# Out-projection in fp32 from a weight scaled in place, and a second LayerNorm by token halves

**Profiler page.** One profiled execution on the slowest core, in us unless ns is written; L12 is line 12 of the kernel. 1 busy time (PEld: TensorE's weight loads), 2 busy tenths in 40 slices (PEclk: granted clock), 3 DMA queues, 4 the chain that ended last, 5 costly groups with the idle time before them and its releaser, 6 DMA issues. The chain is left out here.

```text
span 370.8 us, 5982 instructions; the slowest of 8 cores (365.6 to 370.8 us)
## 1 busy us (share of the span) xinstructions
PE 326.7 (88%) x2136; PEld 261.5 (71%) x2136; DVE 254.5 (69%) x465; ACT 192.3 (52%) x363; POOL 119.1 (32%) x171
## 2 busy tenths in 40 slices
PE   1558799999999999999999988964977899999994
PEld 1448677777777867778988864442753899999993
DVE  2468986889979986799598538987627265444424
ACT  2465275457654286336642487532636575556631
POOL 4356432301231122303122414312013266555530
PEclk9959899999999999999899999998899899999999
DMA  6993302032000057000800134000898457552201
GB/s 176 300 313 111 114 5 27 0 114 57 1 2 0 0 145 196 0 3 0 110 6 0 24 93 150 8 3 3 216 325 311 141 170 230 174 190 63 58 0 57
DMA packets 21157, 36.11 MB, mean 97 GB/s; under 512 B 4488, under 2 KB 6280, under 8 KB 20616
## 3 DMA queue, kind: packets, MB, share of 16 engines
q1 hardware_dynamic: 19016, 34.42, 30.2%
q0 software_dynamic: 2112, 1.31, 2.8%
HBM read 32.12 MB, written 4.92 MB: 100 GB/s over the span
## 5 line engine op out<-in xcount | busy, mean ns | idle before, releaser
L1032 PE MATMUL pj<-xt_hi,w_hi 128*128 128x512 f32 (+4 forms) x208 | 82.8, 398 | 11.0 <-ACT dt_heads L643 6.6
L1034 PE MATMUL pj<-xt_hi,w_lo 128*128 128x512 f32 (+4 forms) x208 | 74.2, 357 | 0.0
L1033 PE MATMUL pj<-xt_lo,w_hi 128*128 128x512 f32 (+4 forms) x208 | 74.0, 356 | 0.0
L605 ACT ACTIVATE raw<-pj 128x512 f32<-128x512 f32 (+1 forms) x46 | 23.4, 509 | 67.6 <-PE pj L1034 67.5
L1032 PEld LDWEIGHTS pj<-xt_hi,w_hi 128*128 128x128 f32 (+1 forms) x208 | 41.0, 197 | 20.0 <-POOL w_lo L457 10.9
L1033 PEld LDWEIGHTS pj<-xt_lo,w_hi 128*128 128x128 f32 (+1 forms) x208 | 41.1, 197 | 8.1 <-issue 3.5
L793 DVE SCALAR_TENSOR_TENSOR even_blocks<-raw,scan_vectors,even_blocks 128x256 f32<-128x256 f32 (+1 forms) x84 | 44.0, 586 | 1.7 <-ACT even_blocks L606 1.6
L1034 PEld LDWEIGHTS pj<-xt_hi,w_lo 128*128 128x128 f32 (+1 forms) x208 | 40.7, 196 | 5.8
L793 DVE SCALAR_TENSOR_TENSOR odd_blocks<-raw,scan_vectors,odd_blocks 128x512 f32<-128x512 f32 x54 | 38.3, 770 | 0.1
L1632 PE MATMUL gu_ps<-xt_hi,gu_w_hi 128*128 128x256 f32 x128 | 36.3, 283 | 0.9 <-DVE xt_lo L1549 0.9
L1634 PE MATMUL gu_ps<-xt_hi,gu_w_lo 128*128 128x256 f32 x128 | 36.2, 283 | 0.0
(11 more groups left out here) (226 smaller groups left out, 701.6 us busy)
## 6 DMA issues: line engine op xcount, KB each, us to landing
gu_w_raw<-in_w_gate SPq DMA_DIRECT2D x16, 256.0 KB, 3.7
gu_w_raw<-in_w_up SPq DMA_DIRECT2D x16, 256.0 KB, 4.8
dn_w_raw<-rotated_dram SPq DMA_DIRECT2D x16, 256.0 KB, 2.8
u_tiles<-in_u SPq DMA_DIRECT2D x3, 1024.0 KB, 9.8
odd_blocks<-in_w_in SPq DMA_DIRECT2D x10, 256.0 KB, 10.4
odd_blocks<-in_w_out SPq DMA_DIRECT2D x2, 1024.0 KB, 8.6
odd_blocks<-in_w_down SPq DMA_DIRECT2D x8, 256.0 KB, 7.8
rotated_dram<-odd_blocks SPq DMA_DIRECT2D x8, 256.0 KB, 2.8
```

The source lines that it names most:

```text
L605: nc.scalar.activation(raw[:, ci % NSL, HALO:HALO + size], src[:, 0:size], ACT.Copy)
L1032: nc.tensor.matmul(dst, w_hi[:, n, k, 0:m], hi[:, k], start=(k == 0), stop=False)
L1033: nc.tensor.matmul(dst, w_hi[:, n, k, 0:m], lo[:, k], start=False, stop=False)
L1034: ins = nc.tensor.matmul(dst, w_lo[:, n, k, 0:m], hi[:, k], start=False, stop=(k == KD - 1))
```

**Timings so far.**

| | before |
|---|---|
| median of 3 runs (lowest to highest) | 371.29 us (370.32 to 382.95) |
| the profiled execution | 372.64 us, span of its slowest core 370.8 us |
| spans of the 8 cores | 365.6 to 370.8 us |
| busy share PE / DVE / ACT / POOL | 88% / 69% / 52% / 32% |
| second phase | starts at 259.3 us; gate/up begins at 293.2 us |

**Task.**

```python
yg = y * silu(z)                                   # y: scan output, 1024 channels
yn = yg * rsqrt(mean(yg * yg, -1) + 1e-5) * norm_weight
x = x + yn @ out_proj_w.T                          # 1024 -> 512
h = layernorm(x)
h = fwht(h * SU_ug) / 64
a = silu(h @ W_gate.T * ws_gate) * (h @ W_up.T * ws_up)   # 512 -> 2048
x = x + (fwht(a * SU_dp) / 64) @ W_down.T * ws_down       # 2048 -> 512
```

**Change tried.** w_out stays in fp32 and is scaled in place by the norm weight (ScalarE, during the chunks); its parts and those of the gated y are gone. The out-projection is one fp32 matmul for each tile and token half. The mean square of the first token half is made at the end of the first phase, that of the second half between the out-projection's matmuls. Late tiles of w_down and the residual are loaded during the first phase into memory of their own or memory that has come free (the last two tiles of w_down at the start of the second phase). The second LayerNorm and the token transposes go by token halves, with the late rotations between them; VectorE takes two of the rotated tiles, ScalarE six. FIRST_OUT is 0, so `first_out` issues nothing. Cut to its core:

```diff
+SCAN_LATE, FIRST_OUT, LATE_BY_VECTOR, LATE_SECOND = 4, 0, 2, 6
...
+        late_mem = sb("late_tiles", [P, SCAN_LATE, DM])
+        ms, g_rs = sb("mean_sq", [P, OT]), sb("gate_rs", [P, OT])
+        first_half = outer.enter_context(nc.psum_tensor("first_half", [P, DM], F32))
...
+            sp.wait_ge(z_done, TI)
+            sp.wait_ge(csp_ready, 1)
+            sp.wait_ge(dtt_ps, NBK)
+            for n in range(SCAN_LATE):
+                sp.dma_start(late_mem[:, n, :], wd[:, EARLY + n, :]).then_inc(late_in[0], 16)
+            sp.wait_ge(o_st_ps, NCH - 1)
+            for i in range(2):
+                sp.dma_start(spare[:, TI + i, :], wd[:, EARLY + SCAN_LATE + i, :]).then_inc(late_in[1], 16)
+            sp.wait_ge(yd_done, GRP * NCH)
+            sp.dma_start(x1[:], a["u"][TOK0[NBK]:].rearrange("(t p) d -> p t d", p=P)).then_inc(residual_in, 16)
...
+            pool.wait_ge(first_rs, 1)
+            nc.gpsimd.tensor_scalar(ms[:, 0:1], ms[:, 0:1], EPS, None, ALU.add).then_inc(first_rs, 1)
+            pool.wait_ge(first_rs, 2)
+            nc.gpsimd.tensor_tensor(g_rs[:, 0:1], ms[:, 0:1], neg_half[:, 0:1], ALU.pow).then_inc(first_rs, 1)
+            pool.wait_ge(first_rs, 3)
...
-                    act.wait_ge(proj_ps, PI0[NBK + 1])
-                    nc.scalar.activation(flat(w_hi[:, out_slot(t)]), o_raw[:, t, :], ACT.Copy).then_inc(o_hi, 1)
+                    act.wait_ge(fv_in, 16)
+                    nc.scalar.activation(o_raw[:, t, :], o_raw[:, t, :], ACT.Copy, scale=nw[:, t:t + 1]).then_inc(o_scaled, 1)
                 o_split += O_SHARE[j]
-            act.wait_ge(o_hi, TI)
+            act.wait_ge(y_fin, NCH // 2)
+            act.wait_ge(yd_done, GRP * (NCH - 1))
+            nc.scalar.activation(first_sq, y[:, :, 0:P], ACT.Square).then_inc(first_squared, 1)
+            act.wait_ge(first_summed, 1)
+            nc.scalar.activation(ms[:, 0:1], pj[1][:, 0:1], ACT.Copy, scale=1.0 / DI).then_inc(first_rs, 1)
...
-                if j:
-                    for t in range(o_split, o_split + O_SHARE[j - 1]):
-                        dve.wait_ge(o_hi, t + 1)
-                        nc.vector.tensor_tensor(flat(w_lo[:, out_slot(t)]), o_raw[:, t, :], flat(r32(w_hi[:, out_slot(t)])), ALU.subtract)\
-                            .then_inc(o_lo, 1)
-                    o_split += O_SHARE[j - 1]
...
+            def first_sums():
+                pe.wait_ge(first_squared, 1)
+                for t in range(TI):
+                    ins = nc.tensor.matmul(pj[1][:, 0:1], first_sq[:, t, :], ones[:, 0:1], start=(t == 0), stop=(t == TI - 1))
+                ins.then_inc(first_summed, 1)
...
-            sp.dma_start(x1[:], a["u"][TOK0[NBK]:].rearrange("(t p) d -> p t d", p=P)).then_inc(residual_and_late_in, 16)
             wd, ro = (w.rearrange("(p b) c -> p b c", b=NI) for w in (w_down, rotd))
-            for e in range(2):
+            for n in range(SCAN_LATE + 2, LATE):
+                sp.dma_start(late[n], wd[:, EARLY + n, :]).then_inc(late_in[n // 2 - 1], 16)
+            for e in range(GU_RAW):
                 load_gu(sp, e)
             for n in range(LATE):
-                sp.dma_start(spare[:, n, :], wd[:, EARLY + n, :]).then_inc(residual_and_late_in, 16)
-            for e in range(2, GU_RAW):
-                load_gu(sp, e)
-            sp.wait_ge(residual_and_late_in, 16 * (1 + LATE))
-            for n in range(LATE):
-                sp.wait_ge(late_done, n + 1)
-                sp.dma_start(ro[:, EARLY + n, :], spare[:, n, :]).then_inc(stored, 16)
+                late_out(sp, n + 1)
+                sp.dma_start(ro[:, EARLY + n, :], late[n]).then_inc(stored, 16)
...
-            def square_and_high(t):
-                if t >= YR:
-                    act.wait_ge(out_done, t - YR + 1)
-                nc.scalar.activation(yg_hi[:, t % YR, :], y[:, t, :], ACT.Copy, scale=nw[:, t:t + 1]).then_inc(hi_done, 1)
-                if t >= YR:
-                    act.wait_ge(sq_summed, t - YR + 1)
-                nc.scalar.activation(sq[:, t % YR, :], y[:, t, :], ACT.Square).then_inc(squared, 1)
-            for t in range(TI):
-                square_and_high(t)
+            def high_tokens(i):
+                act.wait_ge(xnt_ps, i + 1)
+                for k in range(KD):
+                    c0 = k % 2 * P
+                    nc.scalar.activation(f_hi[:, k, i * P:(i + 1) * P], tok_ps[i][k // 2][:, c0:c0 + P], ACT.Copy,
+                                         scale=su_ug[:, k:k + 1]).then_inc(xt_hi_done, 1)
+            def take_late(n):
+                act.wait_ge(late_ps, n + 1)
+                nc.scalar.activation(late[n], dn_ps[n % 2][:], ACT.Copy).then_inc(late_done, 1)
+            for h in range(2):
+                tiles = slice(h * HALF, (h + 1) * HALF)
+                nc.scalar.activation(sq[:, tiles, :], y[:, tiles, P:2 * P], ACT.Square).then_inc(squared, 1)
             act.wait_ge(norm_ps, 1)
-            nc.scalar.activation(ms[:], n_ps[:, 0:OT], ACT.Copy, scale=1.0 / DI).then_inc(ms_done, 1)
+            nc.scalar.activation(ms[:, 1:2], n_ps[:, 1:2], ACT.Copy, scale=1.0 / DI).then_inc(ms_done, 1)
+            high_tokens(0)
             high_weights(0)
-            high_weights(1)
-            for n in range(LATE):
-                act.wait_ge(late_ps, n + 1)
-                nc.scalar.activation(spare[:, n, :], gu_ps[n % 2][:], ACT.Copy).then_inc(late_done, 1)
-            for k in range(KD):
-                act.wait_ge(xnt_ps, k // 2 + 1)
-                nc.scalar.activation(f_hi[:, k, :], xt_ps[k // 2][:, k % 2 * OWN:(k % 2 + 1) * OWN], ACT.Copy,
-                                     scale=su_ug[:, k:k + 1]).then_inc(xt_hi_done, 1)
+            for n in range(LATE_BY_VECTOR, LATE_SECOND):
+                take_late(n)
+            high_tokens(1)
+            for n in range(LATE_SECOND, LATE):
+                take_late(n)
             for o in range(KD):
                 act.wait_ge(xh_ps, o + 1)
                 nc.scalar.activation(xh_hi[:, o, :], hr_ps[o % 2][:, 0:OWN], ACT.Copy).then_inc(xh_hi_done, 1)
+                if o == 1:
+                    high_weights(1)
             high_weights(2)
...
-            def low_and_sum(t):
-                dve.wait_ge(hi_done, t + 1)
-                if t >= YR:
-                    dve.wait_ge(out_done, t - YR + 1)
-                nc.vector.scalar_tensor_tensor(yg_lo[:, t % YR, :], y[:, t, :], nw[:, t:t + 1], r32(yg_hi[:, t % YR, :]),
-                                               ALU.mult, ALU.subtract).then_inc(lo_done, 1)
-                dve.wait_ge(squared, t + 1)
-                if t == 0:
-                    nc.vector.tensor_copy(sqa[:], sq[:, 0, :]).then_inc(sq_summed, 1)
-                else:
-                    dve.wait_ge(sq_summed, t)
-                    nc.vector.tensor_tensor(sqa[:], sqa[:], sq[:, t % YR, :], ALU.add).then_inc(sq_summed, 1)
-            for t in range(TI):
-                low_and_sum(t)
-                if t == TI - 2:
-                    nc.vector.tensor_copy(had[:], had32[:]).then_inc(consts_set, 1)
-                    nc.vector.tensor_scalar(had_neg[:], had32[:], -1.0, None, ALU.mult).then_inc(consts_set, 1)
-                    nc.vector.tensor_scalar(s_gate, s_gate, float(DM) ** -0.5, None, ALU.mult).then_inc(consts_set, 1)
-                    nc.vector.scalar_tensor_tensor(s_up, s_up, float(DM) ** -0.5, su_dp, ALU.mult, ALU.mult).then_inc(consts_set, 1)
-                    chain.inc(nc.vector.tensor_scalar(wsc, wsc, float(INTER) ** -0.5, None, ALU.mult))
-            dve.wait_ge(out_done, TI)
-            dve.wait_ge(g_rs_done, 1)
-            dve.wait_ge(residual_and_late_in, 16 * (1 + LATE))
-            for i in range(OT):
+            nc.vector.tensor_copy(had[:], had32[:]).then_inc(consts_set, 1)
+            nc.vector.tensor_scalar(had_neg[:], had32[:], -1.0, None, ALU.mult).then_inc(consts_set, 1)
+            nc.vector.tensor_scalar(s_gate, s_gate, float(DM) ** -0.5, None, ALU.mult).then_inc(consts_set, 1)
+            nc.vector.scalar_tensor_tensor(s_up, s_up, float(DM) ** -0.5, su_dp, ALU.mult, ALU.mult).then_inc(consts_set, 1)
+            chain.inc(nc.vector.tensor_scalar(wsc, wsc, float(INTER) ** -0.5, None, ALU.mult))
+            scaled = chain.n
+            dve.wait_ge(residual_in, 16)
+            def residual(i):
+                dve.wait_ge(out_done, i + 1)
+                if i:
+                    dve.wait_ge(g_rs_done, 1)
                 nc.vector.scalar_tensor_tensor(x1[:, i, :], o_ps[i][:], g_rs[:, i:i + 1], x1[:, i, :], ALU.mult, ALU.add)\
                     .then_inc(x1_done, 1)
-            for i in range(OT):
                 dve.wait_ge(x1_done, i + 1)
-                chain.inc(nc.vector.bn_stats(stats[:, i, :], x1[:, i, :]))
-            for i in range(OT):
-                chain.wait(dve, OT - 1 - i)
+                chain.link(dve, nc.vector.bn_stats(stats[:, i, :], x1[:, i, :]))
```

(172 more changed lines are left out.)

5 lines of the change are left out of this document (removed).

**Forecast.** VectorE in the last scan chunks, then TensorE waiting for late w_down tiles until 276.04 and rotating them, were taken to set the pace. Savings and added stages summed to +0.3 us, rounded to none: 371.0 us, from 366.5 to 375.0.

**Outcome.** Slower: a run takes 3.4% more time than it did.

| | before | after |
|---|---|---|
| median of the first comparison, four executions each (lowest to highest) | 376.08 us (370.32 to 382.95) | 384.52 us (382.95 to 409.84) |
| ratio to before | | 1.034, 95% interval 1.0281 to 1.0398 |
| the profiled execution, its slowest span | 372.64 us, 370.8 us | 382.95 us, 381.2 us |
| the same two kernels in three later comparisons (on chips 12, 1 and 0), medians | 372.84, 372.54, 373.01 us | 370.62, 370.98, 370.33 us |
| their ratios and intervals | | 0.993 (0.9905 to 0.9953), 0.997 (0.9944 to 0.9995), 0.994 (0.9915 to 0.9961) |

The account below looks back on a forecast made before the run.

Parts of the forecast that it names:

- the remaining 77.6 us stay: Everything behind the transform, gate/up and down to the end, was to keep its 77.6 us.
- strongest way to the other side: Rotations hide the second LayerNorm, out-projection at full clock, transform in 4.7 us: 5 us less, about 366; faster by over 2%: 8%.
- no change that matters: Whole kernel: gains and losses nearly cancel, 371.0 us; 87% for within 2%.
- The subtractions on the path: Last scan chunks: two of three 1.89 us shares of low-part subtractions lie on the path; removing them gives about 3.2 us.
- The new tail: End of first phase: eight one-column fp32 matmuls (1.7 to about 3 us), then ScalarE and GpSimd about 1.4; phase ends 0.3 earlier.
- The out-projection: Second phase: sixteen fp32 matmuls at 0.93 us, 14.9 us, plus 1.7 of sums and about 1 of low clock; rotations from 276.9.
- Rotations and tokens: After the out-projection: 8.5 us of TensorE, held up about 1.5 us by ScalarE's copies, ending at 287.
- The transform: Before gate/up: 4.7 us at full clock instead of 6.5, plus about 2 us waiting behind a weight copy and a subtraction.
- +0.3 us: Whole kernel: the stated sum of all gains and losses, rounded to none.

Follow-up runs that it names:

- the last comparison: The unaltered change against the kernel before, a fourth time, in more rounds on chip 0: 370.33 us, ratio 0.994.
- the second comparison: The unaltered change against the kernel before, on chip 12: 370.62 us, ratio 0.993.

**Why the prediction was wrong.**

**The measured outcome.** The kernel was forecast at 371.0 us, between 366.5 and 375.0, and took 384.52 us in the measured comparison. The main cause is the granted clock: in that comparison's profile six of eight cores fell to 0.81 during the out-projection and, apart from stretches at half clock, stayed there to the end. The step that failed is "the remaining 77.6 us stay": on a core at 0.81 (core 5) gate/up and down took 87.5 us, on a core left at full clock (core 1) 76.9. That is 10.6 of the 16.9 us between these two cores; 5.8 more come between the start of the out-projection and gate/up (39.5 against 33.7 us). The limited cores take 11 to 19 us longer than the other two (378.6 to 381.2 us against 362.7 and 367.3). The prediction had no such case at all; its strongest way to the other side was a faster one, and it gave 5% to slower by over 2%.

**Whether the change caused it.** Not shown, and the runs speak against its being enough. The same program ran 21 times in three later comparisons, each on a chip of its own, with no limited core, and its medians were 370.3 to 371.0 us, 0.3% to 0.7% under the kernel before. The kernel before itself had limited cores in 3 of 56 executions there. The fp32 out-projection put alone into the kernel before, with TensorE busy through all of its 16.1 us, kept the clock at 1.00 in gate/up and down and took 372.6 us, no change; but the whole change kept it too on that chip. With w_out scaled by zero, limited cores still appeared once in twenty executions, and once in six with only an order of weight copies altered. What stays open is what brings the limit, and whether the change makes it likelier where the first comparison ran: there the change had limited cores in six of six executions, and two of four executions of the kernel before were above 380 us, with clocks that are not recorded. Which chip that was is not recorded either.

**The change itself, on undisturbed cores.** Here the forecast of "no change that matters" and of 371.0 us held (370.3 to 371.0 us), but by luck in part, since its errors cancel. The stages below are medians of the eight cores, before in the profile of the kernel before (372.64 us), after in the profile of the change in the last comparison (370.52 us):

- *The subtractions on the path, 3.2 us forecast.* Too small: the four chunks fell from 35.2 to 29.6 us, 5.6 us. Two shares of 1.89 us are already 3.8 us, not 3.2. The prediction took the third, in the last chunk, as free, since VectorE waited 1.90 us for TensorE behind it. But TensorE ran there at the half clock: the last chunk's matmuls into y took 1.94 us on core 6 before and 1.10 us after. From one sum into y to the next it was 9.88, 9.95 and 6.92 us on core 6 before, and 8.08, 7.63 and 5.63 us on core 1 after. So the first two intervals lost 4.1 us, some 0.3 us more than their two shares, and the last lost 1.3 us, in which VectorE still waited 1.81 us for TensorE. That the subtractions ahead brought the half clock is likely, as TensorE had waited 2.80 us for VectorE before these matmuls and waited 1.04 after, but no run isolated it.
- *The new tail, 2.9 us net* (the 3.2 less the 0.3 us by which the phase was to end earlier). Too large: from the last matmul into y to the second phase it went from 3.1 to 3.9 us. The sums took 1.95 us and the steps on ScalarE and GpSimd 1.1, and the sums ran beside VectorE's last two steps.
- *The out-projection, 17.9 us to the first rotation* (its terms add up to 17.6). Near the 18.3 measured, by two errors that cancel. Each fp32 matmul was taken at the rotations' 0.93 us and takes 0.86 at full clock (3.43 us for four), 1.2 us less for sixteen. The low clock at the start was taken at 1 us; on core 1 the first eight took 10.08 us, 3.2 more than at full clock. The stage was 14.5 us with the wait for the late tiles, so 3.8 us were given back here.
- *Rotations and tokens, 10.1 us.* Slightly large: 9.6, against 10.6 before.
- *The transform, 6.7 us.* Too small: 8.2. Scaled to the full clock the old transform was put at 4.7 us; cores of the kernel before that had the full clock took 5.2. The wait behind the weight copy and the subtraction was foreseen (2 us; measured 2.05), but not that the clock is at half after it, on core 1 from 287.1 to 294 us. With the copy and the subtraction put behind the transform, the stage took 5.2 us, the next 9.4 instead of 10.7, and the kernel 367.75 us instead of 370.33.

The prediction's own steps end 0.5 us later at gate/up (287 + 6.7 against 293.2 us), not the +0.3 that it states; neither matters beside the clock.

Summed over the stages, a median core gained nothing (147.1 and 148.1 us from the first chunk on). The 0.3% to 0.7% that the time did gain is mostly that of the slowest core: in the second comparison the mean core took 367.6 us before and 367.1 after, the slowest of eight on average 370.8 and 368.8. The kernel before has a transfer to wait for and a clock that falls on some cores and not on others (transforms of 5.2 and of 6.5 us in one execution); that these are what spread its cores is argued from the trace, not shown.

**What to carry to other kernels.**

A change that closes gaps on TensorE should be compared core by core, with the granted clock beside each span, before a slower time is laid to its instructions: six cores at 0.81 hid a change that is nearly neutral at 1.00. When work is moved between stages, look where it lands in each engine's queue: one weight copy and one subtraction ahead of a short dependent step cost 2.6 us, more than their wait of 2.05, and behind that wait the clock was at half. A new form of a product that is put in alone first, as the fp32 out-projection was here (372.60 against 372.84 us), shows at once whether it or its surroundings bring the gain.

**What the hardware showed beyond that.**

The clock has a third level besides full and half: 0.81, reached 7 to 13 us after the start of the out-projection, in the middle of a row without idle time, and held to the end, over 100 us later, except for stretches at half clock. It strikes pairs of cores (in one execution 0, 1, 4 and 5 ran at 0.905 to 0.924 on average and 2, 3, 6 and 7 at 0.968 to 0.972). Some executions have a pair with a lower mean still: 0.813 and 0.828, with spans of 408.0 and 406.0 us. That need not be a lower level: a core at 0.81 for nearly the whole kernel would have such a mean. No trace of such an execution was kept, so this is not shown.
